# Dense down products of all eight experts in full precision, with one Silu per unit, and the second half sorted sooner

**Profile.** How to read it: one execution, slowest core, us unless ns; L and a number is a source line. 1 busy time by engine, 2 the same in 40 slices (tenths; PEclk the granted TensorE clock), 3 DMA queues, 4 the chain that set the end, 5 groups by cost and what they waited for, 6 DMA issues and landing times.

```text
span 132.2 us, 3395 instructions
## 1 busy us (share of the span) xinstructions
PE 115.1 (87%) x1154; PEld 86.3 (65%) x1154; DVE 99.1 (75%) x316; ACT 90.2 (68%) x202; POOL 61.9 (47%) x95
## 2 busy tenths in 40 slices
PE   5579799599997888998999999997796989999860
PEld 1367577497784635775778676765795777777630
DVE  0363868485969979998999999978779768778640
ACT  3136986445688689999788878786464847576611
POOL 6626599946928954753452678300033033312300
PEclk9999999959999999999999999999999999999999
DMA  2338999930000000000000011165000010000002
GB/s 87 92 74 248 296 342 330 287 73 0 5 0 0 0 0 5 0 0 0 7 0 0 24 49 55 41 171 143 0 7 0 25 59 0 0 5 0 0 5 79
DMA packets 11672, 8.30 MB, mean 63 GB/s; under 512 B 1060, under 2 KB 10504, under 8 KB 11656
## 3 DMA queue, kind: packets, MB, share of 16 engines
q1 hardware_dynamic: 11256, 7.53, 20.4%
q0 software_dynamic: 352, 0.54, 1.3%
q10 hardware_dynamic: 48, 0.02, 0.0%
HBM read 6.00 MB, written 2.08 MB: 61 GB/s over the span
## 4 chain that ended last, share of the span: by engine, by line
PE 56%; ACT 13%; DVE 12%; POOL 8%; issue 6%; DMA 2%; ACTq 0%; DVEq 0%; POOLq 0%
PE bank L1549 4%; ACT hidh L839 4%; PE bank L1596 4%; PE bank L1603 4%; PE bank L1598 4%; PE bank L1633 4%; PE bank L1635 3%; PE bank L1634 3%; ACT hid L842 3%; PE bank L1537 3%; PE bank L1561 3%; PE bank L1443 2%; POOL fg L654 2%; DMA xT<-in_x_dram 2%; PE bank L1539 2%
## 5 line engine op out<-in xcount | busy, mean ns | idle before, releaser
L839 ACT ACTIVATE hidh<-bank 128x512 f16<-128x512 f32 x32 | 19.6, 611 | 5.8 <-PE bank L1635 5.5
L646 POOL TENSOR_TENSOR hidl<-hid,hidh 128x512 f16<-128x512 f32 x7 | 8.1, 1154 | 31.5 <-ACT hid L799 31.5
L1598 PE MATMUL bank<-W2hl,hidh 128*128 128x128 f16 x128 | 17.7, 219 | 0.0
L1596 PE MATMUL bank<-W2hl,hidh 128*128 128x128 f16 x128 | 17.7, 219 | 0.0
L797 ACT ACTIVATE hidh<-bank 128x512 f16<-128x512 f32 x15 | 9.0, 597 | 12.6 <-PE bank L1539 12.5
L623 POOL TENSOR_TENSOR hidl<-hid,hidh 128x512 f16<-128x512 f32 x8 | 10.4, 1306 | 9.6 <-ACT hid L842 9.6
L1596 PEld LDWEIGHTS bank<-W2hl,hidh 128*128 128x128 f16 x128 | 12.5, 98 | 3.4
L1598 PEld LDWEIGHTS bank<-W2hl,hidh 128*128 128x128 f16 x128 | 12.5, 98 | 3.4
L1633 PE MATMUL bank<-zh,W1h 128*128 128x512 f16 x32 | 12.2, 380 | 1.2 <-ACT hid L842 1.1
L1537 PE MATMUL bank<-zg,W1h 128*128 128x128 f16 x60 | 11.0, 220 | 2.1 <-DVE zg L1190 1.7
L1603 PE MATMUL bank<-W2hl,hidl 128*128 128x128 f16 x128 | 12.4, 219 | 0.5 <-DVE hidl L1261 0.5
(11 more groups left out here) (261 smaller groups left out, 358.8 us busy)
## 6 DMA issues: line engine op xcount, KB each, us to landing
W1f<-in_L_ffn_W_dram SPq DMA_DIRECT2D x8, 256.0 KB, 5.5
W2f<-in_L_ffn_W_dram SPq DMA_DIRECT2D x8, 256.0 KB, 6.3
rows_dram<-zero_row SPq DMA_DIRECT2D x1, 990.0 KB, 9.7
xg<-rows_dram SPq DMA_DIRECT2D x5, 198.0 KB, 3.4
xT<-in_x_dram SPq DMA_DIRECT2D x2, 256.0 KB, 2.9
out_dram<-total SPq DMA_DIRECT2D x1, 256.0 KB, 2.1
out_dram<-total SPq DMA_DIRECT2D x2, 128.0 KB, 1.8
rows_dram<-rows,slot_at POOLq DMA_INDIRECT x8, 2.4
```

The source lines that it names most:

```text
L839: act.activation(hidh[:, c, :], up_bank(n)[:, :], ACT.Silu, scale=1.0 / (XS * WS)).then_inc(high_ready, 1)
L1596: pe.matmul(o[:, t], hidh[:, c, t], W2hl[:, e, c, 0, :], start=(c == 0 and i == 0), stop=False, skip_group_check=True)
L1598: pe.matmul(o[:, t], hidh[:, c, t], W2hl[:, e, c, 1, :], start=False, stop=False, skip_group_check=True)
```

**Old kernel.**

- time, median of 3: 133.5 us (132.54 to 135.03)
- profiled execution, its own time: 133.99 us
- its span in the profile: 132.2 us
- TensorE (PE) busy: 115.1 us, 87%
- VectorE (DVE) busy: 99.1 us, 75%
- ScalarE (ACT) busy: 90.2 us, 68%
- GpSimd (POOL) busy: 61.9 us, 47%
- chain that ended last: PE 56%, ACT 13%, DVE 12%, POOL 8%, issue 6%, DMA 2%

**Task.**

```python
router_logits = jnp.einsum('bsd,de->bse', x, Wg)
top_logits, top_idx = jax.lax.top_k(router_logits, TOP_K)
top_w = jax.nn.softmax(top_logits, axis=-1)
combine = jnp.sum(jax.nn.one_hot(top_idx, E, dtype=x.dtype) * top_w[..., None], axis=-2)
...
for e in range(E):
    h = jax.nn.silu(xt @ W1[e]) @ W2[e]
    out = out + cw[:, e:e + 1] * h
```

**Modification.** The dense down product takes fp32 `hid` (stationary) and fp32 `W2f` (moving), four matmuls per unit in place of twelve. ScalarE makes one Silu per unit, VectorE and GpSimd no longer make `hidl` for the dense units. W2 is still split, for the blocks alone, as a step of its own (`down_weights`) with the scale WS left out of W2f; ScalarE and VectorE do it for all 8 experts. The dense gates lose the division by WS. The transposes, the router and the places of the second half move forward in the orders.

```diff
-    POOL_LOW = tuple((e, c) for e in range(4) for c in (0, 2))
+    FULL = 8
+    POOL_LOW = ()
...
     TENSOR_ORDER = """
...
-        finalT:2 unit:3 unit:4 unit:5 unit:6 unit:7 unit:8 finalT:3 unit:9 unit:10
-        unit:11 route_half:0 unit:12 unit:13 unit:14 unit:15 places:0 unit:16 unit:17 residual:0
+        finalT:2 unit:3 finalT:3 unit:4 unit:5 route_half:0 unit:6 unit:7 places:0 unit:8
+        unit:9 unit:10 unit:11 unit:12 unit:13 unit:14 unit:15 unit:16 unit:17 residual:0
...
+        def in_place(n):
+
+            return n >= FOUR and n // FC >= FULL and (n // FC, n % FC) not in POOL_LOW
+
+        def up_free(n):
+
+            return low_part(n // FC, n % FC) if in_place(n) else (hid_ready, n + 1)
...
# ScalarE
+            def down_weights(e):
+
+                act.wait_ge(w_in[e], 32)
+                act.activation(W2hl[:, e, :, 0, :], W2f[:, e, :].rearrange("p (c d) -> p c d", c=FC), ACT.Copy,
+                               scale=WS).then_inc(w2h_ready, 1)
...
-                act.activation(hidh[:, c, :], up_bank(n)[:, :], ACT.Silu,
-                               scale=1.0 / (XS * WS)).then_inc(high_ready, 1)
-                full = hid[:, c, :] if n < FOUR else up_bank(n)[:, :]
+                if e >= FULL:
+                    act.activation(hidh[:, c, :], up_bank(n)[:, :], ACT.Silu,
+                                   scale=1.0 / (XS * WS)).then_inc(high_ready, 1)
+                full = up_bank(n)[:, :] if in_place(n) else hid[:, c, :]
                 act.activation(full, up_bank(n)[:, :], ACT.Silu, scale=1.0 / (XS * WS)).then_inc(hid_ready, 1)
...
# VectorE
-                if (e, c) not in POOL_LOW:
+                if e >= FULL and (e, c) not in POOL_LOW:
                     dve.wait_ge(hid_ready, n + 1)
...
                     dve.tensor_tensor(hidl[:, c, :], full, hidh[:, c, :], ALU.subtract).then_inc(low_dve, 1)
...
# TensorE
-                pe.wait_ge(high_ready, e * FC + c + 1)
-                for i in range(HT):
-                    t = slice(i * P, (i + 1) * P)
-                    pe.matmul(o[:, t], hidh[:, c, t], W2hl[:, e, c, 0, :], start=(c == 0 and i == 0), stop=False,
-                              skip_group_check=True)
-                    pe.matmul(o[:, t], hidh[:, c, t], W2hl[:, e, c, 1, :], start=False, stop=False,
-                              skip_group_check=True)
-                pe.wait_ge(*low_part(e, c))
-                for i in range(HT):
-                    t = slice(i * P, (i + 1) * P)
-                    last = pe.matmul(o[:, t], hidl[:, c, t], W2hl[:, e, c, 0, :], start=False,
-                                     stop=(c == FC - 1 and i == HT - 1), skip_group_check=True)
-                last.then_inc(down_done, 1)
+                if e < FULL:
+                    pe.wait_ge(hid_ready, e * FC + c + 1)
+                    for i in range(HT):
+                        t = slice(i * P, (i + 1) * P)
+                        last = pe.matmul(o[:, t], hid[:, c, t], W2f[:, e, c * P:(c + 1) * P],
+                                         start=(c == 0 and i == 0), stop=(c == FC - 1 and i == HT - 1),
+                                         skip_group_check=True)
+                    last.then_inc(down_done, 1)
...
-                    pe.wait_ge(*low_of(n - 4))
+                    pe.wait_ge(*up_free(n - 4))
```

More of the change, by code:

```diff
@@ L110, in conv_attention_moe_kernel @@
         norm_high:3 keys_copy:2 exp1:1 weights:1 keys_copy:3 exp1:2 weights:2 exp1:3
[L111 to L115, removed]
+        final_copy:0 final_copy:1 unit:0 unit:1 tanh:0 unit:2 turned_copy:2 unit:3 turned_copy:3
+        weights:3 unit:4 rows_high:2 unit:5 rows_high:3 unit:6 tanh_half:0 weights:4 unit:7
+        weights:5 unit:8 weights:6 down_weights:0 unit:9 weights:7 down_weights:1 unit:10
+        down_weights:2 down_weights:3 unit:11 down_weights:4 unit:12 down_weights:5 unit:13
+        down_weights:6 unit:14 down_weights:7 unit:15 unit:16 unit:17 unit:18 unit:19 unit:20
+        unit:21 unit:22 unit:23 unit:24 unit:25 unit:26 unit:27 unit:28 unit:29 unit:30 unit:31"""
     VECTOR_ORDER = """
@@ L124, in conv_attention_moe_kernel @@
         norm1:1 rec1:3 scale_values:3 add1:2 tokens_low:0 stats1:2 tokens_low:1 aggr1:2
[L125 to L131, removed]
+        route_copy:0 add1:3 top_two:0 norm1:2 stats1:3 aggr1:3 one_hots:0 norm1:3 weights_low:2
+        gate_tokens:0 rows_low:2 rows_low:3 top_two_half:0 chosen:0 unit:6 weights_low:3
+        first_slots:0 slots:0 gate_slots:0 blocks:0 unit:10 weights_low:4 down_weights_low:0
+        weights_low:5 down_weights_low:1 down_weights_low:2 unit:14 down_weights_low:3
+        down_weights_low:4 weights_low:6 down_weights_low:5 unit:18
+        down_weights_low:6 weights_low:7 unit:22
+        down_weights_low:7 unit:26 unit:30 turn_copy:0 turn_copy:1 slot_gates:0"""
     GPSIMD_ORDER = """
@@ L135, in conv_attention_moe_kernel @@
         first_weights_low:0 rstd1:0 rstd1:1 residual:2 residual:3 first_weights_low:1
-        rstd1:2 unit:0 unit:1 unit:2 rstd1:3 unit:3 unit:4 unit:5 unit:6 unit:7 unit:8
-        unit:9 unit:10 unit:11 unit:12 unit:13 unit:14 unit:15 scatter:0 scatter:1 scatter:2 scatter:3"""
+        rstd1:2 rstd1:3 scatter:0 scatter:1 scatter:2 scatter:3"""
     WARM_UP = 4
@@ L445, in conv_attention_moe_kernel @@
         total_ready = sem("total_ready")
-        wh_ready = sem("wh_ready")
-        wl_ready = sem("wl_ready")
+        w1h_ready = sem("w1h_ready")
+        w2h_ready = sem("w2h_ready")
+        w1l_ready = sem("w1l_ready")
+        w2l_ready = sem("w2l_ready")
         ws_ready = sem("ws_ready")
@@ L464, in low_part @@
             by_pool = (e, c) in POOL_LOW
-            done = sum(((u // FC, u % FC) in POOL_LOW) == by_pool for u in range(e * FC + c + 1))
+            done = sum(((u // FC, u % FC) in POOL_LOW) == by_pool for u in range(FULL * FC, e * FC + c + 1))
             return low_pool if by_pool else low_dve, done
@@ L470, in up_bank @@
             return pUP[n % 2] if n < FOUR else pUP4[n % 4]
-        def low_of(n):
-            return low_part(n // FC, n % FC)
+        def in_place(n):
+            return n >= FOUR and n // FC >= FULL and (n // FC, n % FC) not in POOL_LOW
+        def up_free(n):
+            return low_part(n // FC, n % FC) if in_place(n) else (hid_ready, n + 1)
         def unit_before(h, e, c, back):
@@ L489, in low_block @@
         def low_block(n):
-            return (low_pool, len(POOL_LOW) + n // 2 + 1) if n % 2 else (low_dve, UNITS - len(POOL_LOW) + n // 2 + 1)
+            dense = UNITS - FULL * FC - len(POOL_LOW)
+            return (low_pool, len(POOL_LOW) + n // 2 + 1) if n % 2 else (low_dve, dense + n // 2 + 1)
         BN_IN = 16 * 7
@@ L616, in unit @@
             def unit(h, e, c, parity):
-                if (e, c) not in POOL_LOW:
-                    return
                 n = (h * E + e) * FC + c
@@ L662, in weights_scale @@
                 pool.wait_ge(w_in[e], 32)
-                for w in (W1f, W2f):
-                    pool.tensor_scalar(w[:, e, :], w[:, e, :], WS, None, ALU.mult).then_inc(ws_ready, 1)
+                pool.tensor_scalar(W1f[:, e, :], W1f[:, e, :], WS, None, ALU.mult).then_inc(ws_ready, 1)
             def first_weights_low(e):
[L668 to L675, removed]
+                pool.wait_ge(w1h_ready, e + 1)
+                pool.tensor_tensor(W1l[:, e, :], W1f[:, e, :], W1h[:, e, :], ALU.subtract).then_inc(wl_pool, 1)
             steps = {"weights_scale": weights_scale, "first_weights_low": first_weights_low,
@@ L823, in weights @@
             def weights(e):
[L825 to L832, removed]
+                if e < POOL_WEIGHTS:
+                    act.wait_ge(ws_ready, e + 1)
+                else:
+                    act.wait_ge(w_in[e], 32)
+                act.activation(W1h[:, e, :], W1f[:, e, :], ACT.Copy,
+                               scale=1.0 if e < POOL_WEIGHTS else WS).then_inc(w1h_ready, 1)
+            def down_weights(e):
+                act.wait_ge(w_in[e], 32)
+                act.activation(W2hl[:, e, :, 0, :], W2f[:, e, :].rearrange("p (c d) -> p c d", c=FC), ACT.Copy,
+                               scale=WS).then_inc(w2h_ready, 1)
             def unit(h, e, c, parity):
@@ L847, in _ @@
                      "exp1": exp_1, "final_copy": final_copy, "turned_copy": turned_copy, "rows_high": rows_high,
+                     "down_weights": down_weights,
                      "tanh": tanhs, "tanh_half": tanh_half,
@@ L1075, in gate_tokens @@
                 dve.wait_ge(tanh_ready, 1)
-                dve.tensor_scalar(g1[:, :, :], tanh[:, r, :], -0.5 / WS, 0.5 / WS, ALU.mult, ALU.add).then_inc(g_ready, 1)
-                dve.tensor_scalar(g2[:, :, :], tanh[:, r, :], 0.5 / WS, 0.5 / WS, ALU.mult, ALU.add).then_inc(g_ready, 1)
+                dve.tensor_scalar(g1[:, :, :], tanh[:, r, :], -0.5, 0.5, ALU.mult, ALU.add).then_inc(g_ready, 1)
```

(23 more changed lines are left out.)

**Forecast.** TensorE was taken to bound the kernel over the dense units; 6.7 + 0.7 - 2.8 - 1.0 = +3.6 us on 133.5 gave 137.1 us, 8 times in 10 between 134.5 and 139.5.

**Outcome.** The kernel now needs 2.0% more time.

The changed kernel takes 135.8 us (median of 10 runs, 134.93 to 136.84) against 133.27 us before (median of 10): a ratio of 1.0196, 95% interval 1.0143 to 1.025. It is slower, clear of noise; whether by more than 2% is not decided, since the interval reaches to both sides of 1.02. Its median lies in a gap between two groups of runs, five at 134.93 to 135.27 us with a mean granted clock of 0.993 or more and five at 136.33 to 136.84 us with 0.987 or less. The profiled execution took 135.2 us with a span of 133.4 us.

The account below looks back on a forecast made before the run.

Parts of the forecast that it names:

- The more than 2% that it held likeliest: Whole kernel: slower by over 2%, chance 0.63, against 0.3 for within 2% and 0.07 for faster by over 2%.
- The pace: Dense down products: four full-precision matmuls take 0.90 us, 0.23 more per unit, 6.7 us over 29 before the blocks.
- The strongest way of not being slower: First blocks held up far less by VectorE and ScalarE, full-precision matmuls at 0.213 us each: 134.3 us.
- Idle time in the units: First up product to first block product: TensorE idles some 4.3 us, 1.5 is left, a gain of 2.8.
- First blocks: Second half's first blocks: three down products add 0.7 us; about 1 us of idle time may go.
- Sorting sooner buys nothing: Second half's sorting: earlier gains nothing, as sorted rows were read back at about 88.8 us, before the last unit ended.

**Why the forecast of 137.1 us was near, and what it missed.**

The changed kernel took 135.8 us against 133.27 before (ratio 1.0196, interval 1.0143 to 1.025). The forecast was 137.1 us with a range of 134.5 to 139.5: direction and range held, and its size of +3.6 us was 1.1 too large. The more than 2% that it held likeliest is not decided by the interval. A dense unit is the work for one expert and 128 hidden columns; from the start of the first up product to the first block product of the second half is called the units below.

**Main cause.** TensorE bounds the dense units, and four full-precision matmuls take it longer than twelve fp16 ones: 0.89 us per down product from start to start against 0.67. With twelve fp16 matmuls put back into the changed kernel, still with one Silu per unit and no subtractions, the time was 128.74 us instead of 135.8, and the units (first up product to first block product) took 44.73 us instead of 50.81. At like clocks (0.993 or more) the changed kernel took 135.12, so 6.4 us of the 7.1 are the pace's. The Trainium skill, in "FP8 and Floating Point Precision", section "TensorE Precision Notes", says that true fp32 goes through the array in four passes. The trace agrees with it: four passes against the three products of the fp16 split are a ratio of 1.33, and 0.89 to 0.67 is 1.33; by that rule the fourth pass, of the two low parts, which the split leaves out, is what costs. The runs show the ratio, and not the passes: the second half's router has full-precision matmuls with 8 moving columns in place of 128, and they still take 0.21 us each.

**The pace, forecast at +0.23 us per unit,** was +0.22: 6.4 us over the 29 down products ahead of the blocks, where 6.7 were forecast. It could be read before the change from full-precision matmuls of the same shape in the token attention, 0.225 us each. The strongest way of not being slower, a pace of 0.213 us as in the second half's router, did not come: the down product's matmuls take 0.223 each, and that router's have 8 moving columns.

**Idle time in the units, forecast to give 2.8 us back,** gave 2.8: the units grew by 3.57 us (47.24 to 50.81) and not by 6.4. The waits went where the forecast had them: ahead of up products TensorE waited 3.3 us for ScalarE before and 0.5 after, for the first block's data 1.65 and 0.41, and 0.6 came new with the transpose moved forward. But the reason given, fewer Silus and no subtractions, is only partly so. With the fp32 down products alone in the kernel before, both Silus and all subtractions kept, the units grew by 4.3 us and not 6.4: 2.1 us of idle time were filled by the slower TensorE itself. The relief of the other engines added 0.7 us net. With the second half's steps at their old places the units took 50.02 us, so the relief alone gave 1.5, and the steps moved forward lost 0.8 of it. At the old pace of TensorE the same relief, with the same early sorting, is worth 2.5 us (47.24 to 44.73). In this kernel the same relief was worth less when the engine that bounds was slower.

**First blocks, forecast at -1.0 us of idle time against +0.7 for three down products,** were mis-sized: from the first block product to the end the time grew by 0.41 us, so at most 0.3 us came back, and with fp32 down products alone, without the relief, it grew by 0.52. Before the selection products TensorE still waits 1.7 us, in two waits, for `outl`, the low part of a block's result that VectorE makes (1.9 before).

**Sorting sooner buys nothing** held. With the second half's transposes, router and places put back to their old times the kernel took 135.6 us beside 135.71, and TensorE's wait for the first block's data was 0.41 us in both.

**Missed altogether: GpSimd's multiplication of W2.** The forecast looked only at the units and the blocks and took all ahead of them as equal. The change also takes a multiplication of 1.46 us from GpSimd, in lines that the diff shown above leaves out:

```diff
-                for w in (W1f, W2f):
-                    pool.tensor_scalar(w[:, e, :], w[:, e, :], WS, None, ALU.mult).then_inc(ws_ready, 1)
+                pool.tensor_scalar(W1f[:, e, :], W1f[:, e, :], WS, None, ALU.mult).then_inc(ws_ready, 1)
```

It stood on the chain of waits 24 us ahead of the units, because GpSimd's fixed order put it before the first reciprocal root of the normalization. Moving that one multiplication in the kernel before took it from 133.8 to 131.98 us, its lowest run from 132.49 to 131.0; putting it back into the changed kernel raised it from 135.8 to 137.69, and pushed the normalized tokens back by 1.5 us. That is the term that the sum lacked: the forecast put all ahead of the units at nothing. With the term the sum would be 3.6 - 1.5 = +2.1 us, against +2.5 measured.

**The sum from the traces:** +3.6 in the units, +0.4 in the blocks, -1.5 for GpSimd, +2.5 us together. That is the difference of the medians, and of the runs at like clocks: the kernel before took 132.49 to 132.81 us in its four runs at 0.993 or more, the changed one 134.93 to 135.27. The two profiled spans differ by only 1.2 us, and they are compared at different clocks: the trace of the kernel before has a stretch at half clock ahead of the units, the one of the changed kernel has none. That the forecast missed by only 1.3 us is luck in part. It lacked a term of 1.5 us, put the pace 0.3 too high and started from 133.5 in place of 133.27; against these 2.0 us stand 0.7 in the blocks, where it was too hopeful.

**What to carry to other kernels.**

Where TensorE bounded this kernel, a full-precision matmul with 128 moving columns was dearer than three fp16 products of the same operands by a third (0.223 against 0.167 us), and the splits on other engines are only worth removing if the waits that they cause cost more than that; measure this from the pace of starts, not from busy times. Before summing a stage, look up in the chain of waits every instruction that the diff removes, however far from the stage it acts on. An engine with a fixed order should do work for later stages after, and not before, the short operation that others wait for.

**What the runs showed of the hardware.**

The granted clock differs from run to run of the same program. Twelve executions of the changed kernel fall into two groups, 134.93 to 135.27 us with a mean granted clock of 0.993 or more, and 136.33 to 136.84 us with 0.987 or less, 1.6 us apart by their medians. Six further executions spread wider: three at 134.96 to 135.18 with 0.992 or more, then 136.24 at 0.987, 137.52 at 0.975 and 138.18 at 0.958. What a stretch at half clock (1.2 GHz of 2.4) costs can be read from two traces with the same program ahead of the units: with late sorting, granted 0.51 and 0.64 from 18 to 22 us, the first up product starts at 44.62, without such a stretch at 43.26, 1.4 us sooner. The clock falls at different places: at 26 to 30 us in the trace of the kernel before, after 2 us in which TensorE was busy for 0.41; at 18 to 24 us in the one with the multiplication put back, after TensorE was busy for 0.80 of 14 to 16 us:

```profile
14.00:16.00 2.00, 0.80 (x8) 0.56 (x7) 2.00 (x7) 2.00 (x8) 1.25 (x2) 1.00 1.07 340
16.00:18.00 2.00, 2.00 (x21) 1.14 (x19) 1.05 (x3) 1.82 (x7) 1.63 (x3) 0.84 1.11 340
18.00:20.00 2.00, 2.00 (x12) 1.55 (x11) 0.69 (x1) 0.71 (x2) 1.93 (x12) 0.50 1.11 332
```

With twelve fp16 matmuls and one Silu, and with the multiplication moved in the kernel before, TensorE was busy for the same 0.80 us from 14 to 16 us, and the clock stayed at full.

The Trainium skill, in "TensorE: Matmul & The Clock Gate", section "What's actually happening", says that activity releases the throttle and that the point at which the clock changes is not tied to the kernel's own start, so that it varies between runs. The runs agree in so far as one program shows clocks from 0.958 to 1.0. A difference of 1.5 us between two single profiles of this kernel says nothing until their clocks have been compared. The kernel before had a granted clock of 0.99 or more in 4 of the 18 runs that stood beside the experiments, the changed one in 9 of its 18; whether the shorter lull of TensorE ahead of 26 us makes the fall rarer, which would be a gain beyond the 1.5 us, no run decides.

Through the 50.8 us of the changed kernel's units, some 26 us of them (29 x 0.89) fp32 matmuls, the granted clock stayed at full. A full-precision matmul with 128 stationary columns takes, from start to start at full clock, 0.21 us with 8 moving columns, 0.22 with 128, and 0.43 with 256 (37.34 to 37.77 us in the trace of the kernel before): from 128 columns on the time goes with the columns, below that it hardly does.
